# Moving an expert schedule and 14 pad writes from the start of one program block into the end of the block before it

## The edit

The schedule's arithmetic, the transpose and the copy of the table go from the start of `ffn` to the end of `attention`, and so do the first 14 of the 32 pad writes; the other 18 follow in `ffn`, one with each row load. GpSimd's wait at the end of `attention` for all row writes to land is dropped; SyncE makes that wait in `ffn`, behind the first two weight loads and ahead of the first row load. The third weight load is issued behind the first row load. The first four of a sequence's twelve row writes go from the next step to the end of the step that computes their places, for which two routing parts run two heads sooner. `rows` and `slot_u` are allocated sooner. VectorE sets `q_st` and `k_st` to zero ahead of `v_aug`.

```diff
+PB = 8
+PADS_SOON = 14
...
+def store_pad(sp, e, pad_at, padt, xs_dram, pads_stored):
+
+    at = sp.value_load(pad_at[0:1, e:e + 1], min_val=e * ER, max_val=e * ER + TOK)
+    ge(sp, pads_stored[e % PB], 16 * (e // PB))
+    sp.dma_start(xs_dram[bass.ds(at, SB)].rearrange("(i q) c -> q i c", q=P),
+                 padt[:].unsqueeze(1).broadcast_to([P, TT, RW])).then_inc(pads_stored[e % PB], 16)
...
+        rows = sb("rows", [P, 2, TT, TOPK, RW])
+        slot_u = sb("slot_u", [P, 2, TT, TOPK], U32)
...
+            sp.wait_ge(s["tab_ready"], 1)
+            for e in range(PADS_SOON):
+                store_pad(sp, e, pad_at, padt, xs_dram, pads_stored)
+            sp.wait_ge(s["tab_ready"], 2)
...
                     if n6:
-                        scatter(n6, places[0:1] if i == 0 else places[1:5])
+                        scatter(n6, places[4:5] if i == 0 else places[5:7])
...
                 if n6:
-                    scatter(n6, places[5:7])
+                    scatter(n6, places[7:8])
                 if n0 or n4:
...
-                    scatter(n6, places[7:9])
+                    scatter(n6, places[8:12])
...
-                    scatter(n6, places[9:12])
+                if n5:
+                    scatter(n5, places[0:4])
                 if m.n == 1:
                     constants()
 
             steps(step)
-            for i in range(2):
-                pool.wait_ge(xs_stored[i], B // 2 * 16 * TT * TOPK)
...
+            act.wait_ge(s["tabT_ready"], 1)
+            act.wait_ge(s["tab_ready"], 1)
+            a.activation(tab[:].rearrange("p a c -> p (a c)"), ps_m[0][0:1, 0], ACT.Copy).then_inc(s["tab_ready"], 1)
...
-                           14: (16,), 15: (17,)}
+                           12: (16,), 13: (17,)}
...
+            dve.wait_ge(s["rank_used"], B)
+            v.tensor_copy(pad_at[:], run[0:1]).then_inc(s["tab_ready"], 1)
+            v.tensor_tensor(cnt[:], run[:], base[:], ALU.subtract).then_inc(s["sched"], 1)
...
+            v.tensor_scalar(tabf[:, 1:2], tabf[:, 1:2], blk[:, 0:1], float(E * EB), ALU.add, ALU.min)\
+                .then_inc(s["sched"], 1)
...
+            pe.wait_ge(s["sched"], 12)
+            bank = use(0, "tab_ready", 2)
+            for i in range(2):
+                ins = t.transpose(bank[0:1, 0, i * P:(i + 1) * P], tabf[:, i:i + 1], ident[:])
+            ins.then_inc(s["tabT_ready"], 1)
...
-            def pad(e):
-
-                at = sp.value_load(pad_at[0:1, e:e + 1], min_val=e * ER, max_val=e * ER + TOK)
-                sp.dma_start(xs_dram[bass.ds(at, SB)].rearrange("(i q) c -> q i c", q=P),
-                             padt[:].unsqueeze(1).broadcast_to([P, TT, RW]))\
-                    .then_inc(pads_stored[e % PB], 16)
...
-            for g in range(3):
+            for g in range(2):
                 weights(g)
-            sp.wait_ge(s["tab_ready"], 2)
-            for e in range(3):
-                pad(e)
+            for i in range(2):
+                sp.wait_ge(xs_stored[i], B // 2 * 16 * TT * TOPK)
             for j in range(N):
-                if j + 3 < E:
-                    pad(j + 3)
                 load(j)
+                if j == 0:
+                    weights(2)
+                if j + PADS_SOON < E:
+                    store_pad(sp, j + PADS_SOON, pad_at, padt, xs_dram, pads_stored)
...
-            v.tensor_tensor(cnt[:], run[:], base[:], ALU.subtract).then_inc(s["sched"], 1)
-            v.tensor_copy(pad_at[:], run[0:1]).then_inc(s["tab_ready"], 1)
```

More of the change, by code:

```diff
@@ L79, in steps @@
         body(*batches, Batch(t + 1, None, None))
+def store_pad(sp, e, pad_at, padt, xs_dram, pads_stored):
[3 more added lines that the diff above has]
+                 padt[:].unsqueeze(1).broadcast_to([P, TT, RW])).then_inc(pads_stored[e % PB], 16)
 def attention(nc, x, cT, wmod, wqT, wkT, wvT, woT, bq, bk, bv, bo, spiral, helix, gate_w, h2_dram, x1_dram, modr_dram,
-              xs_dram, ident, padt, base, run):
+              xs_dram, ident, padt, base, run, tab, pad_at, xs_stored, pads_stored):
     ctx = ExitStack()
@@ L140, in attention @@
         o_lo = sb("o_lo", [P, KD, S], F32R)
-        rows = sb("rows", [P, 2, TT, TOPK, RW])
         sel_f = sb("sel_f", [P, MG])
@@ L168, in attention @@
         slot_f = sb("slot_f", [P, TT, TOPK])
-        slot_u = sb("slot_u", [P, 2, TT, TOPK], U32)
+        one_e = sb("one_e", [P, E])
+        blk_i = sb("blk_i", [P, 1], I32)
+        blk = sb("blk", [P, 1])
+        cnt = sb("cnt", [P, E])
+        nb = sb("nb", [P, E])
+        cum = sb("cum", [P, E])
+        past = sb("past", [P, E])
+        nbp = sb("nbp", [P, E])
+        ex = sb("ex", [P, 2])
+        tabf = sb("tabf", [P, 2])
         ps1 = [ctx.enter_context(nc.psum_tensor(f"ps1_{i}", [P, TT, S], F32)) for i in range(2)]
@@ L187, in attention @@
             modT_ready modT_done modr_stored bc_loaded h2t_half h2t_ready base_set masks_set rows_set
-            rows_copied ids_put pad_set""".split()
+            rows_copied ids_put pad_set
+            one_set blk_set sched tabT_ready tab_ready""".split()
         s = {n: sem(n) for n in names}
@@ L191, in attention @@
         stacked = [[sem(f"stacked{i}{m}") for m in range(KD)] for i in range(2)]
-        xs_stored = [sem(f"xs_stored{i}") for i in range(2)]
         block = ctx.enter_context(nc.Block())
@@ L299, in constants @@
                 pool.wait_ge(s["rows_set"], 1)
+                g.memset(one_e[:], 1.0).then_inc(s["one_set"], 1)
+                g.iota(blk_i[:], pattern=[[0, 1]], base=0, channel_multiplier=1).then_inc(s["blk_set"], 1)
+                pool.wait_ge(s["blk_set"], 1)
+                g.tensor_copy(blk[:], blk_i[:]).then_inc(s["blk_set"], 1)
             def scatter(n, tiles):
@@ L359, in step @@
                         .then_inc(s["h1_lo_ready"], 1)
-                if n6:
-                    scatter(n6, places[9:12])
+                if n5:
+                    scatter(n5, places[0:4])
                 if m.n == 1:
@@ L768, in step @@
                     if m.n == 1 and h == 7:
+                        for st in (q_st, k_st):
+                            v.memset(st[64:P].bitcast(F32), 0.0).then_inc(s["rest_zero"], 1)
                         v.memset(v_aug[:], 1.0).then_inc(s["v_ones"], 1)
                         modulation2()
-                        for st in (q_st, k_st):
-                            v.memset(st[64:P].bitcast(F32), 0.0).then_inc(s["rest_zero"], 1)
                         dve.wait_ge(s["iota_done"], 2)
@@ L810, in _ @@
             steps(step)
+            dve.wait_ge(s["rank_used"], B)
+            v.tensor_copy(pad_at[:], run[0:1]).then_inc(s["tab_ready"], 1)
+            v.tensor_tensor(cnt[:], run[:], base[:], ALU.subtract).then_inc(s["sched"], 1)
+            dve.wait_ge(s["sched"], 1)
+            v.tensor_scalar(nb[:], cnt[:], 1.0 / SB, (SB - 1.0) / SB - 0.498, ALU.mult, ALU.add)\
+                .then_inc(s["sched"], 1)
+            dve.wait_ge(s["sched"], 2)
+            v.tensor_scalar(nb[:], nb[:], ROUND, None, ALU.add).then_inc(s["sched"], 1)
+            dve.wait_ge(s["sched"], 3)
+            v.tensor_scalar(nb[:], nb[:], ROUND, 1.0, ALU.subtract, ALU.max).then_inc(s["sched"], 1)
+            dve.wait_ge(s["sched"], 4)
+            dve.wait_ge(s["one_set"], 1)
+            v.tensor_tensor_scan(out=cum[:], data0=one_e[:], data1=nb[:], initial=0.0, op0=ALU.mult, op1=ALU.add)\
+                .then_inc(s["sched"], 1)
+            dve.wait_ge(s["sched"], 5)
+            dve.wait_ge(s["blk_set"], 2)
+            v.tensor_scalar(past[:], cum[:], blk[:, 0:1], None, ALU.is_le).then_inc(s["sched"], 1)
+            dve.wait_ge(s["sched"], 6)
+            v.tensor_reduce(ex[:, 0:1], past[:], axis=AX.X, op=ALU.add).then_inc(s["sched"], 1)
+            v.tensor_tensor(nbp[:], past[:], nb[:], ALU.mult).then_inc(s["sched"], 1)
+            dve.wait_ge(s["sched"], 8)
+            v.tensor_reduce(ex[:, 1:2], nbp[:], axis=AX.X, op=ALU.add).then_inc(s["sched"], 1)
+            dve.wait_ge(s["sched"], 9)
+            v.scalar_tensor_tensor(out=tabf[:, 1:2], in0=ex[:, 0:1], scalar=float(EB), in1=ex[:, 1:2], op0=ALU.mult,
+                                   op1=ALU.subtract).then_inc(s["sched"], 1)
+            v.tensor_scalar(tabf[:, 0:1], ex[:, 0:1], E - 1.0, None, ALU.min).then_inc(s["sched"], 1)
+            dve.wait_ge(s["sched"], 11)
+            v.tensor_scalar(tabf[:, 1:2], tabf[:, 1:2], blk[:, 0:1], float(E * EB), ALU.add, ALU.min)\
+                .then_inc(s["sched"], 1)
         @block.tensor
@@ L990, in _, with ffn @@
             steps(step)
-def ffn(nc, wall, h2_dram, x1_dram, modr_dram, xs_dram, yk_dram, ident, padt, base, run, out):
+            pe.wait_ge(s["sched"], 12)
[3 more added lines that the diff above has]
+            ins.then_inc(s["tabT_ready"], 1)
+def ffn(nc, wall, h2_dram, x1_dram, modr_dram, xs_dram, yk_dram, ident, padt, tab, pad_at, xs_stored, pads_stored, out):
     ctx = ExitStack()
@@ L1004, in ffn @@
```

(20 more changed lines are left out.)

## The computation

```python
B, S, D, H = 16, 256, 256, 16          # as called here
h = layernorm(x) * (1 + ca) + sa
x = x + ga * attention(h)              # softmax over 256 keys, 16 heads of 16
h = layernorm(x) * (1 + cb) + sb
scores = sigmoid(h @ gate_w)           # 32 experts
topk_w, topk_i = top_k(scores, 6)
topk_w = topk_w / (sum(topk_w) + 1e-20)
routed = sum over the six experts of topk_w * (silu(h @ wg[e]) * (h @ wu[e])) @ wd[e]
shared = (silu(h @ sg) * (h @ su)) @ sd
x = x + gb * (routed + shared)
```

## Where the time went without the edit

| | before |
|---|---|
| median of 3 executions | 1112.26 us |
| profiled execution, its time | 1116.9 us |
| profiled execution, its span | 1115.2 us |
| PE busy | 894.7 us (80%) |
| DVE busy | 859.5 us (77%) |
| GpSimd busy | 660.2 us (59%) |
| ScalarE busy | 642.8 us (58%) |
| DMA moved | 204.40 MB, mean 183 GB/s |
| mean granted clock of TensorE | 0.912 of full speed |

### Its profile

How to read it: one execution, slowest core, us unless ns; L and a number is a source line. 1 busy time by engine, 2 the same in 40 slices (tenths; PEclk the granted TensorE clock), 3 DMA queues, 4 the chain that set the end, 5 groups by cost and what they waited for, 6 DMA issues and landing times. The chain is left out here.

```text
span 1115.2 us, 24642 instructions
## 1 busy us (share of the span) xinstructions
PE 894.7 (80%) x7421; PEld 821.9 (74%) x7421; DVE 859.5 (77%) x2278; ACT 642.8 (58%) x1377; POOL 660.2 (59%) x874
## 2 busy tenths in 40 slices
PE   5379999999999999884007777999999999566662
PEld 5368888888888888774006677999999999565662
DVE  4756888888888888875026888999889899368887
ACT  3246777777777777562115666777777777422220
POOL 4222246666666666667702767777777777534544
PEclk9589999999999999995558999999999999687887
DMA  5797889989999999733259985666666664388884
GB/s 142 86 105 109 125 138 182 180 180 180 181 181 182 182 182 171 173 112 121 102 185 309 303 266 172 195 198 192 184 188 185 180 189 115 114 291 295 300 284 173
DMA packets 149011, 204.40 MB, mean 183 GB/s; under 512 B 19875, under 2 KB 125581, under 8 KB 148880
## 3 DMA queue, kind: packets, MB, share of 16 engines
q1 hardware_dynamic: 123120, 147.47, 56.4%
q0 software_dynamic: 21408, 51.18, 15.4%
q10 hardware_dynamic: 4352, 4.20, 1.1%
HBM read 96.52 MB, written 80.80 MB: 159 GB/s over the span
## 5 line engine op out<-in xcount | busy, mean ns | idle before, releaser
L1156 POOL DMA_INDIRECT yk_scratch<-y_sb,iw x254 | 270.4, 1064 | 127.8 <-ACT y_sb L1214 53.4
L1414 PE MATMUL ps_gu<-x_hi,gu_s 128*96 128x256 f32 x1272 | 276.9, 303 | 49.2 <-DVE act L1395 39.9
L1414 PEld LDWEIGHTS ps_gu<-x_hi,gu_s 128*96 128x96 f32 x1272 | 197.7, 174 | 52.2 <-issue 38.6
L309 POOL DMA_INDIRECT xs_scratch<-rows,slot_u x192 | 193.0, 1005 | 59.5 <-issue 54.5
L613 DVE TENSOR_REDUCE mx<-ps 128x2 f32<-128x512 f32 x256 | 174.9, 685 | 55.9 <-PE ps L861 53.4
L462 ACT ACTIVATE pt<-ps 128x512 f32<-128x512 f32 x256 | 153.0, 608 | 85.6 <-PE ps L875 79.7
L1414 PE MATMUL ps_gu<-x_lo,gu_s 128*96 128x256 f32 x636 | 186.7, 294 | 0.0
L873 PE MATMUL ps<-q_st,k_st 128*128 128x256 f32 x512 | 139.0, 294 | 5.8 <-ACT pt L462 5.0
L875 PE MATMUL ps<-nmx,sel 128*128 128x256 f32 x512 | 132.5, 281 | 0.0
L861 PE MATMUL ps<-k_st,q_st 128*128 128x256 f32 x512 | 114.9, 306 | 17.6 <-DVE k_st L772 14.2
L1414 PE MATMUL ps_y<-wd_s,a_hi 96*128 96x256 f32 x636 | 123.2, 287 | 7.0 <-DVE a_lo L1398 5.1
(11 more groups left out here) (199 smaller groups left out, 2073.5 us busy)
## 6 DMA issues: line engine op xcount, KB each, us to landing
xin<-xs_scratch SPq DMA_DIRECT2D x127, 264.0 KB
wres<-yk_scratch SPq DMA_DIRECT2D x16, 1536.0 KB, 6.8
wres<-in_wall SPq DMA_DIRECT2D x7, 1280.0 KB, 6.8
xs_scratch<-padt SPq DMA_DIRECT2D x33, 264.0 KB, 4.1
q_st<-qk_hi SPq DMA_DIRECT2D x64, 128.0 KB
k_st<-qk_hi SPq DMA_DIRECT2D x64, 128.0 KB
q_st<-qk_lo SPq DMA_DIRECT2D x64, 128.0 KB
k_st<-qk_lo SPq DMA_DIRECT2D x64, 128.0 KB
```

The source lines that it names most:

```text
L309: g.indirect_dma_start(out=xs_dram, out_offset=bass.IndirectOffsetOnAxis(ap=slot_u[:, n.p, j, k:k + 1], axis=0), in_=rows[:, n.p, j, k], i ...
L1156: g.indirect_dma_start(out=yk_dram, out_offset=bass.IndirectOffsetOnAxis(ap=iw[:, c % IB, i, 0:1], axis=0), in_=y_sb[:, c % YB, i], in_off ...
L1414: ins = t.matmul(out, a, b, start=start and i == 0, stop=stop and i == len(terms) - 1)
```

## A guess before measuring

The prediction took GpSimd's row writes, ending the attention, and the expert block's late first product, behind schedule, pads and first row load, as bounds. Savings of 1.3 + 2 + 9.7 = 13 us gave 1099 us, range 1093 to 1106.

## On the chip

New time over old: 0.9923, so faster.

The changed kernel takes 1105.74 us (median of 16 executions, 1100.56 to 1110.91) against 1113.2 us for the kernel before (16 executions, 1110.52 to 1117.85). The two medians lie 7.5 us apart. The ratio on record is 0.9923 with a 95% interval of [0.9908, 0.9939], a gain of 8.6 us (6.8 to 10.2), not the 13 that were forecast.

The account below looks back on a forecast made before the run.

Parts of the forecast that it names:

- One row write fewer behind the last Newton step, 1.3 us: End of the attention: GpSimd has 28 instead of 29 row writes left, so its end moves 1.3 us sooner.
- The wait for the writes to land, 2 us: Between attention and experts: no longer waiting for row writes to land saves 2 us; the rest of 8.9 us stays.
- Schedule and pads, 9.7 us: Start of expert block: first row load issued at about 2.5 instead of 12.2 us, first product 9.7 us sooner, about +13.3.
- That the later pads give nothing more behind the first product: Expert loop: held by DVE's and ACT's work, DVE 84% busy, not by pads; the shift is kept to the end.
- The loss that the prediction named as the other side: Sixteen attention steps: earlier row writes delay GpSimd's splits about 1 us each, pads crowd row writes; about 1116 us; slower 0.03.

## Review

### Why the prediction's time held, though its sum did not

The main cause of the outcome: the pads and the schedule that left the start of the expert block save about 7 us there, and the dropped wait 1.7 us. These make up the 8.6 us measured, since two side effects in the attention, a gain of 6 to 7 us and a loss of 8 us, nearly cancel. The prediction saw neither of the two as a term. In the two profiled executions the difference adds up as follows (after less before; a Newton seed is the operation on VectorE from which GpSimd's Newton steps for a reciprocal root start, once in each step of the attention, and a unit of the experts is marked by VectorE's product into `act`):

| stretch | before | after | difference |
|---|---|---|---|
| start to the third Newton seed | 56.9 | 49.6 | -7.3 |
| third to last seed (the attention's steps) | 460.7 | 468.7 | +8.0 |
| last seed to the end of the last row write | 42.0 | 41.6 | -0.4 |
| last row write to the next block | 8.9 | 7.2 | -1.7 |
| start of the block to unit 28 of the experts | 127.6 | 120.5 | -7.2 |
| unit 28 to the end | 419.1 | 421.7 | +2.6 |
| sum | 1115.2 | 1109.2 | -6.0 |

Without the last stretch, in which both kernels run the same instructions, the sum is -8.6.

- *One row write fewer behind the last Newton step, 1.3 us: right.* From the end of GpSimd's last Newton operation to the end of the last row write pass 36.8 us (28 writes) with the change and 38.1 us (29 writes) before. It did not show as an earlier end. The seed itself came later, and GpSimd, busy with a row write, took the Newton step up 1.1 us after its seed instead of 0.25, which leaves -0.4 in the table.
- *The wait for the writes to land, 2 us: right.* The change of blocks takes 7.2 us instead of 8.9 in each of the five kernels that were traced without the wait.
- *Schedule and pads, 9.7 us: mis-sized, and here the sum failed.* The prediction shifted the first product by as much as the first row load. That load did move from +12.2 to +1.8 us into the block, but the first product only from +22.96 to +17.52, 5.4 us. TensorE transposes the rows of three loads ahead of the first product, so the third row load counts. It was issued 9.3 us sooner, but landed 8.5 instead of 4.7 us behind its issue. The third row load on SyncE and the transposes that wait for it, before and after:

```profile
586.02 0.39 SPq L1101 DMA_DIRECT2D xin<-xs_scratch  x1
590.70 1.12 PE L1428 MATMUL ps_x<-ident,xin 128*128 128x128 f32 x4 [0.34 <-DMA xin<-xs_scratch]
...
575.30 0.39 SPq L1145 DMA_DIRECT2D xin<-xs_scratch  x1
583.84 1.11 PE L1431 MATMUL ps_x<-ident,xin 128*128 128x128 f32 x4 [0.36 <-DMA xin<-xs_scratch]
```

  The step that failed was the shift itself: it left the time from issue to landing as it was, as if the transfers had been idle during the wait. Before, the first weights (2.6 MB) moved while SyncE still waited for schedule and pads; now four weight loads (3.9 MB), the rows and the pads that follow them share the first 17 us. The windows from the block's start to the landing of the third row load, before and after, show it (the last two numbers are the share of time that the DMA engines are busy and GB/s):

```profile
568.51:590.70 22.19, 2.82 (x11) 1.52 (x11) 6.92 (x19) 3.82 (x5) 0.42 (x3) 0.50 0.91 303
567.10:583.80 16.70, 2.23 (x8) 1.43 (x8) 4.68 (x6) 3.42 (x4) 0.00 (x0) 0.50 0.97 340
```

  The engines were 91% busy before and moved 6.7 MB; now they are 97% busy and move 5.7 MB. The 1 MB between them is about that of the pads ahead of the third row load, six of 0.27 MB before and two now. With the row loads put ahead of the third and fourth weight load the first product came at +12.6 us, and the kernel still took 1106.5 us: the next row load then came 5.9 us late. With the pads alone put back into the expert block, unit 28 came 5.2 us later than with the whole change (one execution). So the order of the loads does not bound this stretch, and the bytes do as far as was tried; what a pad costs by its bytes and what by the wait for it stays open. The term's worth up to unit 28 is 7.2 us.
- *That the later pads give nothing more behind the first product: nearly right.* Units 0 to 28 took 101.1 us before and 99.9 with the change.
- *The loss that the prediction named as the other side: there, with another cause.* It feared about 1 us in each step from the sooner row writes on GpSimd. The steps are longer by 0.66 us, 28.67 against 28.01, but through VectorE: the slot reduction of 0.86 us went ahead of the copy from PSUM into `v_aug`, and TensorE waits 0.76 us for that bank of PSUM in each step. In the kernel before, with only the two routing parts two heads sooner and the row writes where they were, the step became 28.75 us and the kernel 11 us slower (ratio 1.0099). In the changed kernel, with the reduction behind `v_aug` and the row writes as soon as before, the step was 28.00 us and the kernel took 1100.4 us (ratio to the kernel before 0.987). A cast that had become longer, 0.95 instead of 0.17 us, was not the cause: with it short again and the reduction still ahead, the step stayed at 28.67 us.
- *The order of the clears of `q_st`, `k_st` and `v_aug`: left out of the sum, and worth 5 to 7 us.* The diff showed two lines change places, and the prediction passed over them: its rows begin at 536 us, and this stretch lies at the start of the kernel. With that part alone in the kernel before, the first scores started at 40.3 instead of 45.6 us, the third seed came 6.0 us sooner, and the kernel took 1109.6 us (ratio 0.9956 [0.9935, 0.9977], a gain of 2.6 to 7.2 us).

That the 1105.7 us lie within the range of 1093 to 1106, by 0.3 us, is thus owed in part to chance: a term 2.5 us too large, a gain of 6 to 7 us that was not seen and a loss of 8 us that was given only as the other side.

What stays open is the last row of the table. Behind unit 28 all eight traced kernels run the same instructions, and their profiled executions differ by up to 8 us there (413.4 to 421.7 us); the sixteen times of the changed kernel spread over 10 us. The difference arises between units 60 and 126, which take 170.8 to 178.1 us. There ScalarE waits for earlier result writes to land and so free its buffer `y_sb`: 5.3 us in all in the shortest of these stretches, 27.6 us in the longest (the changed kernel) and 22.7 us in the kernel before. Why the writes land later in one execution than in another was not tried.

### What to carry to other kernels

A line that changes place in an engine's order is a change of its own, even without a new operation: for each, look in the trace at what stands behind it on that engine and who waits for that. When a wait ahead of a block is taken away, ask what the transfers did during it: loads that had landed in its shadow then stand in the queue ahead of what one wanted sooner. If the queues were already busy in that stretch, as here, the estimate to make is the bytes that remain over the rate, and not the issue time of one load. And a forecast needs the rows of every stretch that the diff touches, not only of the one that it is about.

### What the runs showed of the hardware

The cast of 128x12 slots took 0.95 us instead of 0.17 in the changed kernel. Its end falls on that of a GpSimd operation: GpSimd's subtraction ran from 401.42 to 402.69 us, the cast from 401.76 to 402.71. VectorE's addition into `v_aug`, which reads one operand from PSUM, kept its 0.74 us, though the same subtraction ran beside its end. One head later the cast took 0.11 us. The timeline of GpSimd in the changed kernel, for that step:

```profile
401.42 1.27 POOL L386 TENSOR_TENSOR h_lo<-h,h_hi 128x512 fp32r<-128x512 f32 x1 [0.62 <-ACT h_hi L404]
```

The Trainium skill, page "SBUF — State Buffer", section "Who interferes with whom", says that casts can enter a mode that takes the port pair shared with GpSimd, when their operands meet its conditions, and that the one that comes second is blocked until the other is done; this trace agrees, with the cast 0.8 us longer in each step. The longer cast did not set the length of the steps, as the run with the cast moved shows (28.67 us with and without).

The row load issued at 572.18 us, behind four weight loads of 3.9 MB, was first used at 582.37 us, 10 us later, and in the run with the rows ahead of those weights the same load, issued at 570.72 us, at 574.98 us. The Trainium skill, page "DMA: Bandwidth & Descriptors", section "Queues, rings and completion order", says that each DMA engine takes the descriptors of a ring in their order; these two loads agree with it.
